# Own stages of an eight-core attention and expert network: order of the work on each engine, warming products, and who splits the maxima

**Profiler page.** The page is one execution under the profiler, slowest core; times in us unless marked ns, Lnnn a source line. Parts: engine busy times, 40 slices in busy tenths (PEclk is TensorE's granted clock), DMA queues, the critical chain, the costliest instruction groups (busy, mean ns, idle before and its releaser), DMA issues.

```text
span 449.4 us, 9197 instructions; the slowest of 8 cores (441.0 to 449.4 us)
## 1 busy us (share of the span) xinstructions
PE 377.7 (84%) x3262; PEld 281.4 (63%) x3262; DVE 244.5 (54%) x757; ACT 260.2 (58%) x602; POOL 158.2 (35%) x362
## 2 busy tenths in 40 slices
PE   4598999999889879999877889996765567999996
PEld 1475666666556435889754458884443345899996
DVE  5786777877687341795634335763546343432222
ACT  5177888888778846867532543343431344667663
POOL 8347447445421124599643430512122101000000
PEclk9599999999999999999987988998886695999999
DMA  5523645554655006301058920204000000000000
GB/s 163 123 80 98 177 116 171 144 133 153 171 139 193 1 15 210 142 31 42 2 90 244 345 74 1 71 1 187 3 1 0 1 1 1 1 1 1 9 1 6
DMA packets 39781, 37.60 MB, mean 84 GB/s; under 512 B 3717, under 2 KB 36664, under 8 KB 38712
## 3 DMA queue, kind: packets, MB, share of 16 engines
q1 hardware_dynamic: 39736, 37.01, 28.1%
HBM read 29.78 MB, written 7.21 MB: 82 GB/s over the span
## 4 chain that ended last, share of the span: by engine, by line
PE 33%; DVE 7%; POOL 4%; issue 3%; ACT 2%; DMA 1%; SPq 0%; POOLq 0%; DVEq 0%
PE bank L2236 9%; PE bank L2290 8%; DVE h_nmax L1862 3%; PE bank L1814 2%; PE bank L1945 2%; PE bank L1918 2%; PE bank L1847 2%; POOL h_nparts L1874 2%; POOL h_nrest L1879 1%; PE bank L1963 1%; PE bank L1846 1%; ACT qs L1895 1%; PE bank L1783 1%; POOL h_rstd L1715 1%; PE bank L1909 1%
## 5 line engine op out<-in xcount | busy, mean ns | idle before, releaser
L701 DVE TENSOR_REDUCE a_nmax<-bank 128x2 f32<-128x512 f32 x128 | 82.6, 687 | 27.8 <-PE bank L417 27.4
L636 ACT ACTIVATE a_probs<-bank 128x512 f32<-128x512 f32 x128 | 70.1, 609 | 13.3 <-PE bank L440 12.5
L1862 DVE TENSOR_REDUCE h_nmax<-bank 128x2 f32<-128x512 f32 (+1 forms) x48 | 30.0, 643 | 42.8 <-PE bank L1847 31.3
L2236 PE MATMUL bank<-xnT,expert_weights 128*128 128x128 f32 x384 | 52.5, 282 | 0.8 <-DVE xnT L2266 0.8
L417 PE MATMUL bank<-ks,qs 96*128 96x256 bf16 x256 | 49.5, 274 | 2.9 <-DMA ks<-a_k_dram 2.1
L440 PE MATMUL bank<-qs,ks 128*128 128x256 bf16 x256 | 48.8, 274 | 2.2 <-ACT qs L604 2.1
L2236 PEld LDWEIGHTS bank<-xnT,expert_weights 128*128 128x128 f32 x384 | 47.9, 197 | 1.5 <-DVE xnT L2266 1.0
L1929 ACT ACTIVATE own_probs<-bank 128x512 f32<-128x512 f32 (+1 forms) x48 | 26.5, 562 | 27.6 <-PE bank L1918 27.1
L458 PE MATMUL bank<-a_probs,vaug 128*32 128x256 f32 x512 | 34.3, 385 | 2.5 <-ACT a_probs L636 2.5
L440 PEld LDWEIGHTS bank<-qs,ks 128*128 128x128 bf16 x256 | 20.9, 97 | 18.0 <-ACT a_probs L636 7.8
L1296 PE MATMUL bank<-xnT,expert_weights 128*128 128x256 f32 x132 | 31.0, 384 | 0.6 <-ACT xnT L223 0.3
(11 more groups left out here) (331 smaller groups left out, 782.5 us busy)
## 6 DMA issues: line engine op xcount, KB each, us to landing
expert_weights<-in_f_weights SPq DMA_DIRECT2D x8, 1024.0 KB, 11.2
expert_weights<-in_f_weights SPq DMA_DIRECT2D x8, 792.0 KB, 6.4
ks<-a_k_dram SPq DMA_DIRECT2D x32, 96.0 KB, 3.9
expert_weights<-in_f_weights SPq DMA_DIRECT2D x4, 768.0 KB, 10.4
qs<-a_q_dram SPq DMA_DIRECT2D x14, 192.0 KB, 3.1
a_k_dram<-a_parts SPq DMA_DIRECT2D x8, 192.0 KB, 2.1
a_q_dram<-a_parts SPq DMA_DIRECT2D x7, 192.0 KB, 2.1
ks<-a_k_dram SPq DMA_DIRECT2D x6, 192.0 KB, 3.2
```

The source lines that it names most:

```text
L636: act.activation(probs[:, h % (2 * QUARTER), :], c.psum[SCB[(H * b + h) % len(SCB)]][:, :], ACT.Exp, scale=SCALE).then_inc(exp_done, 1)
L701: dve.tensor_reduce(nmax[:, h // 8, :, h % 8], c.psum[MAXB[h % 2]][:, :].rearrange("p (t k) -> p t k", t=2), AXX, ALU.max, negate=True).th ...
L1862: dve.tensor_reduce(h.nmax[:, g // 4, g % 4 * 2:g % 4 * 2 + 2], bank[:, 0:2 * width].rearrange("p (h k) -> p h k", h=2), AXX, ALU.max, neg ...
L2236: i = pe.matmul(bank[:, b * P:(b + 1) * P], self.w[:, e, b, :], h.xnT, start=True, stop=True)
```

**Starting point.**

- time, median of 3 runs: 449.69 us (448.88 to 452.71)
- the profiled execution: its own time: 451.11 us
- its span on the slowest core (core 1): 449.4 us
- spans of the 8 cores: 441.0 to 449.4 us
- mean granted PE clock of the cores: 0.928 to 0.942
- busy, share of the span: PE, ACT, DVE, POOL: 84%, 58%, 54%, 35%

**Computes.**

```python
x = x + L0_xattn(layernorm(x), ctx)   # plain
x = x + L0_ffn(layernorm(x))          # 32 experts with a capacity over all 8 sequences
x = x + L1_xattn(layernorm(x), ctx)   # with biases, full mask
x = x + L1_ffn(layernorm(x))          # 8 experts, each token takes the nearest centroid, SiLU gate
x = x + L2_xattn(layernorm(x), ctx)   # rotary, causal
x = x + L2_ffn(layernorm(x))          # ternary weight: one 128x128 product of quantised rows
x = x + L3_xattn(layernorm(x), ctx)   # key mask
x = x + L3_ffn(layernorm(x))          # 16 experts, top 4, exact GELU, hidden 512

att = softmax(q @ k.T * scale)        # in every attention, per head
o = att @ v
```

**Modification.** The split of the maxima moves from POOL's list to DVE's and is written in four operations in place of five; the third operation writes the low part by subtraction. PE takes the maxima's scores of a half further ahead: all eight pairs are made before or at the start of that half's loop, in the first attention during the loop of the other half. New products of an identity with itself (`warm`), whose result nobody reads, stand at places in PE's list. The output projection of half 0 moves earlier in the loop of half 1. The ternary stage's turn and product of half 0 move into the last two steps of the second attention, and its DVE steps for half 1 stand among those of the third attention. The keys of the second attention use other PSUM banks while they are made, and their PE work comes after the first maxima. `choose_nearest` follows the first gated unit. Calls on ACT follow the same order.

```diff
-    def split_max(self, chain, pool, t, s):
+    def split_max(self, chain, dve, t, s):
         own, h = self.own, self.own.halves[t]
-        pool.wait_ge(own.max_read, PAIRS * self.order(t) + 4 * (s + 1))
-        at_least(pool, h.mT_ready, 2 * self.n + s - 1)
+        dve.wait_ge(own.max_read, PAIRS * self.order(t) + 4 * (s + 1))
+        at_least(dve, h.mT_ready, 2 * self.n + s - 1)
+        if self.n == 0 and s == 0:
+            dve.wait_ge(own.parts_cleared, OWN)
         src = h.nmax[:, s, :]
-        for n in range(PARTS):
-            dst = h.nparts[:, s, 1 + 8 * n:9 + 8 * n]
-            i = pool.tensor_scalar(dst, src, 1.0, 1.0, ALU.mult, ALU.mult)
-            if n == PARTS - 1:
-                i.then_inc(h.nsplit, 1)
-            else:
-                chain(i)
-                chain(pool.tensor_tensor(h.nrest[:, :], src, dst, ALU.subtract))
-                src = h.nrest[:, :]
+        high, middle, low = (h.nparts[:, s, 1 + 8 * n:9 + 8 * n] for n in range(PARTS))
+        chain(dve.tensor_copy(high, src))
+        dve.tensor_tensor(middle, src, high, ALU.subtract).then_inc(h.middle_made, 1)
+        chain(dve.tensor_tensor(h.nrest[:, :], src, high, ALU.subtract))
+        dve.wait_ge(h.middle_made, 2 * self.n + s + 1)
+        dve.tensor_tensor(low, h.nrest[:, :], middle, ALU.subtract).then_inc(h.nsplit, 1)
...
+    def warm(self, pe, t, n):
+        bank = self.own.halves[t].values_bank
+        for _ in range(n):
+            pe.matmul(bank[:, :], self.c.identb[:, :],
+                      self.c.identb[:, :].unsqueeze(1).to_broadcast([P, CHUNK // P, P]), start=True, stop=True)
     def tensor_step(self, pe, t, g):
         self.scores(pe, t, g)
-        if g + 5 < PAIRS:
-            self.max_scores(pe, t, g + 5)
-        if g == 3:
-            self.turn_max(pe, t, 1)
         if g % 2 and g > 1:
             self.weigh(pe, t, g // 2 - 1)
...
+            dve.wait_ge(h.gates_ready, self.n + 1)
         at_least(dve, own.added, k - 1)
         y = self.down_bank(t, e)[:, 0:D]
...
@@ -2490,50 +2494,76 @@
         keep_warm(c, pe, MAX1, HEAD_WARM)
         a1.turn(pe, 0)
         a1.query(pe, 0)
+        a1.turn(pe, 1)
+        a1.warm(pe, 0, 3)
+        a1.query(pe, 1)
+        a1.place(pe, 0, 0)
+        a1.place(pe, 0, 1)
+        a1.max_scores(pe, 0, 0)
+        a1.max_scores(pe, 0, 1)
+        a1.place(pe, 1, 0)
+        a1.max_scores(pe, 0, 2)
+        a1.place(pe, 1, 1)
+        a1.max_scores(pe, 0, 3)
         keys2.tensor_keys(pe)
         keys2.tensor_values(pe)
-        a1.place(pe, 0, 0)
-        a1.place(pe, 0, 1)
+        a1.max_scores(pe, 0, 4)
+        a1.max_scores(pe, 0, 5)
+        a1.turn_max(pe, 0, 0)
+        a1.warm(pe, 0, 2)
+        a1.max_scores(pe, 0, 6)
         pe.wait_ge(keys2.k_taken, 1 + keys2.rope)
         pe.wait_ge(keys2.v_copied, 1)
-        for g in range(5):
-            a1.max_scores(pe, 0, g)
-        a1.turn_max(pe, 0, 0)
-        def open_second(a, g):
+        def switch(a, m):
+            a.weigh(pe, 0, 3)
+            if m < 5:
+                a.max_scores(pe, 1, m)
+            a.turn_heads(pe, 0, 0)
+            if m < 6:
+                a.max_scores(pe, 1, m + (m < 5))
+                a.warm(pe, 1, 4)
+            a.turn_max(pe, 1, 0)
+            a.warm(pe, 1, 2)
+            if m < 7:
+                a.max_scores(pe, 1, 6)
+            a.turn_heads(pe, 0, 1)
+        def second_loop(a, g):
+            a.tensor_step(pe, 1, g)
             if g == 0:
-                a.turn(pe, 1)
+                a.max_scores(pe, 1, 7)
+                a.turn_out(pe, 0)
             if g == 1:
-                a.query(pe, 1)
+                a.project_out(pe, 0)
             if g == 2:
-                a.place(pe, 1, 0)
-            if g == 3:
-                a.place(pe, 1, 1)
-            if g >= 4:
-                a.max_scores(pe, 1, g - 4)
+                a.turn_max(pe, 1, 1)
         for g in range(PAIRS):
             a1.tensor_step(pe, 0, g)
-            open_second(a1, g)
+            if g == 0:
+                a1.max_scores(pe, 0, 7)
+            if g:
+                a1.max_scores(pe, 1, g - 1)
+            if g == 2:
+                a1.turn_max(pe, 0, 1)
         a1.weigh(pe, 0, 3)
-        a1.max_scores(pe, 1, 4)
+        a1.turn_heads(pe, 0, 0)
         a1.turn_max(pe, 1, 0)
+        a1.warm(pe, 1, 2)
+        a1.turn_heads(pe, 0, 1)
         for g in range(PAIRS):
-            a1.tensor_step(pe, 1, g)
-            if g < 2:
-                a1.turn_heads(pe, 0, g)
-            if g == 2:
-                a1.turn_out(pe, 0)
-            if g == 3:
-                a1.project_out(pe, 0)
-            if g == 7:
+            second_loop(a1, g)
+            if g == 5:
                 f1.turn(pe, 0)
+            if g == 6:
+                f1.score(pe, 0)
...
         for g in range(PAIRS):
-            a2.tensor_step(pe, 1, g)
-            if g < 2:
-                a2.turn_heads(pe, 0, g)
-            if g == 2:
-                a2.turn_out(pe, 0)
-            if g == 3:
-                a2.project_out(pe, 0)
+            second_loop(a2, g)
+            if g == 6:
+                f2.turn(pe, 0)
+            if g == 7:
+                f2.multiply(pe, 0)
         a2.weigh(pe, 1, 3)
-        f2.turn(pe, 0)
         a2.turn_heads(pe, 1, 0)
         a2.turn_heads(pe, 1, 1)
-        f2.multiply(pe, 0)
+        a2.warm(pe, 1, 4)
+        a3.turn(pe, 0)
         a2.turn_out(pe, 1)
+        a3.query(pe, 0)
         a2.project_out(pe, 1)
-        a3.turn(pe, 0)
-        a3.query(pe, 0)
+        a2.warm(pe, 1, 5)
         a3.place(pe, 0, 0)
         a3.place(pe, 0, 1)
+        a3.warm(pe, 1, 2)
         for g in range(4):
             a3.max_scores(pe, 0, g)
+        a3.warm(pe, 0, 4)
+        a3.max_scores(pe, 0, 4)
+        a3.max_scores(pe, 0, 5)
+        a3.turn_max(pe, 0, 0)
+        a3.warm(pe, 0, 2)
         f2.turn(pe, 1)
-        a3.max_scores(pe, 0, 4)
-        a3.turn_max(pe, 0, 0)
         for g in range(PAIRS):
             a3.tensor_step(pe, 0, g)
             if g == 0:
                 f2.multiply(pe, 1)
+                a3.max_scores(pe, 0, 6)
+            if g == 1:
+                a3.max_scores(pe, 0, 7)
             if g == 2:
                 a3.turn(pe, 1)
             if g == 3:
+                a3.turn_max(pe, 0, 1)
                 a3.query(pe, 1)
             if g == 5:
                 a3.place(pe, 1, 0)
                 a3.place(pe, 1, 1)
             if g >= 6:
-                a3.max_scores(pe, 1, g - 6)
-        a3.weigh(pe, 0, 3)
-        for g in range(2, 5):
-            a3.max_scores(pe, 1, g)
-        a3.turn_max(pe, 1, 0)
+                a3.max_scores(pe, 1, 2 * g - 12)
+                a3.max_scores(pe, 1, 2 * g - 11)
+        switch(a3, 4)
         for g in range(PAIRS):
-            a3.tensor_step(pe, 1, g)
-            if g < 2:
-                a3.turn_heads(pe, 0, g)
-            if g == 2:
-                a3.turn_out(pe, 0)
-            if g == 3:
-                a3.project_out(pe, 0)
+            second_loop(a3, g)
+            if g == 5:
+                f3.turn(pe, 0)
             if g == 6:
-                f3.turn(pe, 0)
-            if g == 7:
                 f3.score(pe, 0)
         a3.weigh(pe, 1, 3)
...
@@ -2799,38 +2846,37 @@
         a1.normalise(dve, 0)
         a1.normalise(dve, 1)
         a1.split(chain, dve, 0)
-        for g in range(5):
+        a1.split(chain, dve, 1)
+        for g in range(7):
             a1.head_max(dve, 0, g)
-        def rest_of_maxima(a, t, g):
-            if g < 3:
-                a.head_max(dve, t, g + 5)
+            if g == 3:
+                a1.split_max(chain, dve, 0, 0)
         for g in range(PAIRS):
-            rest_of_maxima(a1, 0, g)
-            if g == 1:
-                a1.split(chain, dve, 1)
-            if g >= 4:
-                a1.head_max(dve, 1, g - 4)
-        a1.head_max(dve, 1, 4)
-        for g in range(PAIRS):
-            rest_of_maxima(a1, 1, g)
-            if g < 2:
-                a1.take_heads(chain, dve, 0, g)
-            if g == 3:
-                a1.add_out(chain, dve, 0)
-                f1.take_moments(chain, dve, 0)
-                f1.normalise(chain, dve, 0)
-                f1.rescale(dve, 0)
-                f1.norms(chain, dve, 0)
-        f1.choose_nearest(chain, dve, 0)
+            if g == 0:
+                a1.head_max(dve, 0, 7)
+                a1.split_max(chain, dve, 0, 1)
+            if g:
+                a1.head_max(dve, 1, g - 1)
+            if g == 4:
+                a1.split_max(chain, dve, 1, 0)
+        a1.take_heads(chain, dve, 0, 0)
+        a1.take_heads(chain, dve, 0, 1)
+        a1.head_max(dve, 1, 7)
+        a1.split_max(chain, dve, 1, 1)
+        a1.add_out(chain, dve, 0)
+        f1.take_moments(chain, dve, 0)
+        f1.normalise(chain, dve, 0)
+        f1.rescale(dve, 0)
+        f1.norms(chain, dve, 0)
         for e in range(f1.E):
             f1.vector_step(dve, 0, e)
```

(226 more changed lines are left out.)

3 lines of the change are left out of this document (1 added, 2 removed).

**Estimate beforehand.** It took in-order TensorE to bound 225 to 382 us, idle 38.8 us, with another 19 us lost to the lower clock. Terms 9 + 4 + 8 - 3 = 18 us gave 431 us, with 420 to 442 holding it 8 times in 10.

**Outcome.** The edit saved 5.9% of the run time.

| | before | after |
|---|---|---|
| median time | 450.47 us | 425.0 us |
| ratio to before, 95% interval | | 0.9409 [0.9332, 0.9486] |
| span of the profiled execution, slowest core | 449.4 us (core 1) | 423.6 us (core 5) |
| mean granted PE clock of the cores | 0.928 to 0.942 | 0.966 to 0.983 |
| busy PE, DVE, POOL, us | 377.7, 244.5, 158.2 | 371.5, 251.5, 145.7 |

The kernel is 5.9% faster by the ratio, some 26.6 us.

A forecast was written before the change was run, and what follows sets the result against it.

The forecast's parts named there:

- 3 us for the warming products: Charge for 36 added products of 512 columns, 0.22 us each, 8 us in all, mostly inside waits: 3 us lost.
- bridge of 328 to 350 us: Stretch after the second attention where TensorE idles 9.5 us; moving the ternary stage's first product out shortens it by 4 us.
- warming as the source of the clock: Between 225 and 382 us, warming raises the clock where low and saves 8 of the 19 us lost to it.
- The ternary term of 4 us: Ternary stage's first product moves into the attention before it; the passage at 328 to 350 us gets 4 us shorter.
- The split's term of 9 us: Of TensorE's ten waits for GpSimd's split, 12.7 us, 9 us return with eight maxima ahead and VectorE splitting.
- way to end slower: TensorE stands before warming and the second attention's ternary turn: 8 us warming, some 6 us new waits; 456 us, chance 0.06.
- the last experts at no change: From 382 us on, TensorE is busy 62.67 of 67.4 us at full clock; nothing there changes, so no gain.

**Why the prediction came close, and where it went wrong.**

The prediction was 431 us with a range of 420 to 442; 425.0 was measured. It summed four terms: 9 us for TensorE's waits for the split of the maxima, 4 us for moving the ternary stage's first product, 8 us of clock from warming, less 3 us for the warming products, together 18 us. The gain was 5.9%, some 26.6 us, and three of the four terms did not measure as the prediction argued them. That the sum came out near is in part luck: it priced warming and one move of the ternary stage, which gave little, and had no price for most of what the order gave.

**The main cause is the new order of the engines' lists inside the attentions**: maxima further ahead, the second half prepared earlier, the output projection of the first half earlier. With the split back on GpSimd and no warming, the new order alone took 429.33 us (ratio to before 0.9503), some 22 us of the 26.6; with the passage from the second to the third attention in the old order as well, it still took 432.62 us (0.9537). The parts overlap: on top of the split's move, which alone took 439.76 us (0.9732), the order without warming (427.41 us, 0.9456) is worth 2.8%, 12.5 us. So it is worth 12.5 to 22 us, more than any other part in either sequence.

TensorE takes its list in order, and in the old list it came to the turn of the split maxima with little left ahead of it. Before, it stood 12.7 us there; with the new order alone 6.6 us. From the first own instruction to the last experts the order alone shortened TensorE's idle time by 14.4 us (38.5 to 24.1): 6.1 of them are these waits, 3.7 its waits for the ternary stage's normalised rows (4.8 to 1.1), and the rest is spread over smaller ones. Its busy time fell by 6.2 us (119.1 to 112.9) with no product fewer, at a clock of 0.90 and 0.88 in place of 0.85 and 0.82. The prediction had a term for the waits for the split only, joined with the split's move, and none for what else the order does.

**What else the order does.** One such place is seen in the traces. In the second attention before, the product for the output projection of half 0 stood behind the turn of the maxima's second group (TensorE's timeline before):

```profile
324.78 0.39 PE L1918 MATMUL bank<-qs,ks 128*128 128x128 bf16 x4
326.53 0.23 PE L1888 MATMUL bank<-identb,h_nparts 128*32 128x128 bf16 x1 [1.36 <-POOL h_nparts L1874]
326.63 0.65 PE L1945 MATMUL bank<-own_probs,vaug 128*32 128x128 f32 x16
327.20 0.49 PE L1992 MATMUL bank<-a_wo,h_oT 128*128 128x128 f32 x2
...
330.33 1.14 PE L1945 MATMUL bank<-own_probs,vaug 128*32 128x128 f32 x32 [0.62 <-ACT x L1954]
333.39 0.33 PE L1720 MATMUL bank<-ident,xn 128*128 128x128 f32 x1 [1.92 <-DVE xn L2422]
```

The projection, which starts the chain of the ternary stage, came late, and TensorE then waited 1.92 us for that chain's end. The wait of 1.36 us ahead of it was not what mattered: with only the split moved to VectorE, in the old order, that wait was 0.93 us and the later one still 1.93. In the kernel with the new order but the old passage (split on GpSimd, no warming), the projection stands ahead of that turn of the maxima, and TensorE reached the ternary turn without a wait:

```profile
321.14 1.14 PE L1946 MATMUL bank<-own_probs,vaug 128*32 128x128 f32 x32 [0.62 <-ACT x L1955]
322.20 0.33 PE L1721 MATMUL bank<-ident,xn 128*128 128x128 f32 x1
```

So the chain was hidden there without the ternary stage's new place; that the earlier projection did it is read from the traces and was not tried alone. The timeline before shows as well that the second attention's loop ran to 331.4 us; the prediction's bridge of 328 to 350 us held its last 3.4 us.

**The step that failed first: warming as the source of the clock.** The prediction took 8 us less 3 us for it. Taking the warming products out of the full change cost 0.5%, some 2 us (ratio 0.9456 against 0.9409, intervals overlapping); with the split on GpSimd it cost nothing that can be told (0.9503 against 0.9499). The clock did rise, in the stretch from the nearest to the last experts from 0.88 to 0.94 in the latter pair, between its levels of 1.2 and 2.4 GHz, but that stretch took 97.8 us without and 97.4 us with warming. Of the 8 us the clock gave back some 4.6 there (busy time times one minus the clock fell from 9.5 to 4.9 us), and the 29 products in that stretch cost some 6.4 at 0.22 us each. So TensorE's busy time rose by 2.5 us (78.81 to 81.28), its idle time fell by 2.9, and the sum is nearly nothing. Much of the clock's recovery needed no warming: of the 20 us lost to the lower clock before (37.28 us busy at 0.85 and 81.82 at 0.82), 13 were left with the order alone, 8 with order and warming, 4 in the full change. The Trainium skill puts it as "Whether your matmuls stay warm is determined by **your loop nest**" ("TensorE: Matmul & The Clock Gate", section "Loop structure matters more than you think"); here the trace agrees for the order of a list, with 0.952 to 0.971 as the cores' mean clock under the order alone against 0.928 to 0.942 before.

**The ternary term of 4 us** was put on the wrong move. Turn and product of half 0 back behind the loop, all else kept: 426.49 us, no difference that can be told from 425.0 (ratios 0.9446 and 0.9409, intervals overlapping). The passage itself, from the end of the second attention's last product with the values to the first scores of the third, did get shorter, and by more than 4 us: 19.1 us before, 13.0 after. But with turn and product back behind the loop it took 14.7 us, 1.7 more, and the stretch from the first product of the nearest experts up to it 56.9 in place of 58.5, 1.6 less. With the split on GpSimd and no warming the passage took 16.7 us where only the order inside the attentions was new, and 13.1 with the whole new order.

**The split's term of 9 us** has no single size, since it overlaps with the order. In the old order the split's move alone gave 12 us (439.76 us, 0.9732); on top of the new order it gives 2 to 4 us (0.9503 to 0.9456 without warming, 0.9499 to 0.9409 with it). Of the 12 us, TensorE's waits for the split account for 5.9 (12.7 to 6.8 us). The rest is mostly clock: in the first attention it rose from 0.85 to 0.96, and TensorE's busy time for the same products fell by 4.5 us. The prediction also did not see GpSimd's own list: the last split of the first attention held the preparation of the routers and the root for the next norm behind it, and those 2.8 us of preparation stood on the chain. Taking them off it was worth about 1 us in the old order (9.2 to 8.2 us from the last maximum to the nearest experts). In the new order with the split still on GpSimd, VectorE waited 4.0 us for that root.

**The prediction's way to end slower**, TensorE standing before warming and before the ternary turn, was seen on a small scale only: one wait of 1.54 us for the ternary chain inside the loop, and none of VectorE's splits held TensorE for more than 0.2 us in its products.

What stays open: how the 21 us of the order inside the attentions divide between the lead of the maxima, the earlier second half, the earlier projection and the other banks of the second attention's keys. No kernel took these apart. Warming alone in the old order, where the clock was lowest, was not tried either, so its price there is unknown. The prediction put the last experts at no change; they got 1.0 us shorter (66.0 to 65.0), and no run shows why.

**What to carry to other kernels.**

Where engines run in-order lists and meet at semaphores, look for the instruction at which the list stops and ask what stands behind it that does not need it: that is what a wait can cost, on the waiting engine and on the one that makes the value. Parts of a change that attack the same wait do not add: undo each from the full change and do each alone before giving it a price (here the split's move gave 12 us alone, 2 to 4 us on top). Charge warming for its own products: here it raised the clock of a stretch of 97 us from 0.88 to 0.94 and left the stretch as long as it was, since the products took as much of TensorE's time as the clock gave back.

**What the runs showed of the hardware.**

VectorE's four operations on 128x8 tiles took 0.71 us from the end of the last maximum to their own end, and the turn began 0.04 us later; GpSimd's five took 1.43 us (251.57 to 253.00 us on the chain of the kernel with the new order alone), each 0.20 us with about 0.08 us between. The granted clock recovered with fewer waits alone: in the first attention it was 0.85 before, 0.90 with only the new order and 0.96 with only the split moved, without a warming product in either; in the full change, with seven there, it was 1.00.
